# Second layer norm, router scores and weight split moved into the attention loop and the first shared-expert tiles of a graph-attention plus mixture-of-experts kernel

## The edit

For graphs 0 and 1 the norm is made by VectorE inside the attention loop, as soon as the graph's second layer is done (the inverse root by integer shift and four Newton steps, on VectorE), and TensorE transposes the rows and makes the router's logits during units 4 and 7, which prepare a unit of layer 0 and no unit. Graph 2 is normed by VectorE behind the last score, graph 3 behind the split; both are transposed, and their logits made, inside shared tiles 0 to 2. The normed rows overwrite `x_sb`, and their transposes overwrite them in turn, so the shared expert loads and transposes nothing. The sums after attention are stored to `out` graph by graph, and the shared outputs are added to them in DRAM by accumulating stores from GpSimd. The first half of the shared weights is split by ScalarE and GpSimd in unit 7, the second half by ScalarE and VectorE behind the loop. The score ring has 5 buffers and not 6. `counts` stands in shared tile 6 (after tile 2 before) and the `enter`s in tiles 9 to 12, four a tile (two a tile in tiles 7 to 14 before). The diff, cut to its core:

```diff
-    RING = 6
+    RING = 5
...
+    EARLY, LATE = (0, 1), (2, 3)
...
+        COUNTS_AT, ENTERS_AT = (6, 1), 9
...
+        NORM_IN = {4: 0, 7: 1}
...
+        NORM_TURN_AT, NORM_LOGITS_AT = (1, 3, 5, 7), (9, 10)
+        SPLIT_HIGH_AT, SPLIT_LOW_AT = 8, 12
...
+            def store_sum(g):
+
+                sp.wait_ge(x2_ready, HP * (g + 1))
+                sp.dma_start(graph_rows(out, g), x_sb[:, NC * g:NC * (g + 1), :]).then_inc(x2_out[g], 16)
+
+            def store_normal(g):
+
+                sp.wait_ge(xn_ready, NC * (g + 1))
+                sp.dma_start(graph_rows(xn_rows, g), x_sb[:, NC * g:NC * (g + 1), :]).then_inc(xn_out[g], 16)
...
-            with sp.Fori(0, TT // 4) as j:
-                for i in range(4):
-                    sp.wait_ge(xn_ready, 4 * j + i + 1)
-                    sp.dma_start(xn_rows[bass.ds((4 * j + i) * P, P), :], rows_sb[i]).then_inc(xn_out[i], 16)
-            for i in range(4):
-                sp.wait_ge(xn_out[i], 16 * (TT // 4 + 1))
-            sp.wait_ge(turned, TT + TURNS_FREE)
...
+            def first_split_low(n):
+
+                p, a, b = SPLIT_COLS[n]
+                pool.wait_ge(hi_ready, p + 1)
+                low = nc.gpsimd.tensor_tensor(split[:, WL + a:WL + b], w_stage[:, a:b], split[:, a:b].bitcast(f32), ALU.subtract)
+                if b == PIECES[p][1]:
+                    low.then_inc(lo_ready, 1)
...
-            def shared_add(t, i, nth):
-
-                pool.wait_ge(sum_copied, t + 1)
-                pool.wait_ge(tile_out[i], 16 * nth + 16)
-                pool.sem_inc(pool_waited, 1)
-                nc.gpsimd.tensor_tensor(y_sb[:, i, :], sum_sb[:], x_sb[:, bass.ds(t, 1), :].rearrange("p a d -> p (a d)"),
-                                        ALU.add).then_inc(y_ready, 1)
-
-            def shared_tile(t, i, nth, first=False):
+            def add_rows(t, i):
+
+                if t == 0:
+                    for g in range(G):
+                        pool.wait_ge(x2_out[g], 16)
+                if t < TT - 1:
+                    pool.wait_ge(sum_copied, t + 1)
+                else:
+                    pool.wait_ge(y_ready, 1)
+                nc.gpsimd.dma_start(out[t * P:(t + 1) * P, :], y_sb[:, i, :], accum_op=ALU.add).then_inc(tile_out[i], 16)
...
+            def copy_normal(g, at):
+
+                n = norm_step[g]
+                if at in NORM_TURN_AT:
+                    c = NORM_TURN_AT.index(at)
+                    act.wait_ge(prep_done, n + c + 1)
+                    act.wait_ge(xn_out[g], 16)
+                    nc.scalar.activation(tile_T(NC * g + c), prep_ps.rearrange("p (k q) -> p k q", k=KC), ACT.Copy).then_inc(prep_copied, 1)
...
+            def shared_x(t, i):
+                nc.scalar.activation(xT_hi[:, i, :, :], tile_T(t), ACT.Copy).then_inc(xT_ready, 1)
...
-            act.wait_ge(x2_ready, G * HP)
-            for u in range(SH):
-                for p, (a, b) in enumerate(PIECES):
-                    act.wait_ge(raw_in[p], 16 * (u + 1))
-                    nc.scalar.activation(split[:, 2 * u * WL + a:2 * u * WL + b], w_stage[:, u * WL + a:u * WL + b], ACT.Copy).then_inc(hi_ready, 1)
-            act.wait_ge(var2_done, 1)
-            nc.scalar.activation(rstd[:], rstd[:], ACT.Sqrt).then_inc(std2_done, 1)
...
-            def shared_x(t, i):
-                act.wait_ge(turned, TT + t + 1 + TURNS_FREE)
-                nc.scalar.activation(xT_sb, tr_ps[:, i, :, :], ACT.Copy)
-                nc.scalar.activation(xT_hi[:, i, :, :], tr_ps[:, i, :, :], ACT.Copy).then_inc(xT_ready, 1)
...
+            second_split(0)
+            act.wait_ge(x2_ready, G * HP - 1)
+            shared_silu(0)
+            second_split(1)
+            copy_late(0)
+            copy_late(1)
+            second_split(2)
+            act.wait_ge(elu_done, TILES // 8)
+            shared_hidden(0)
+            copy_late(2)
+            copy_late(3)
+            shared_silu(1)
+            shared_hidden(1)
...
+            def normal_deviation(g):
+
+                a, b = NC * g, NC * (g + 1)
+                for t in range(a, b):
+                    last = nc.vector.bn_aggr(mv[:, t, :], stats[:, t, :])
+                then(last)
+                v, y, bits = newton[:, 0, a:b], rstd[:, a:b], newton[:, 1, a:b].bitcast(i32)
+                then(nc.vector.tensor_scalar(v, mv[:, a:b, 1], EPS, None, ALU.add))
+                then(nc.vector.tensor_scalar(bits, v.bitcast(i32), 1, None, ALU.logical_shift_right))
+                then(nc.vector.tensor_scalar(y.bitcast(i32), bits, -1.0, float(0x5f3759df), ALU.mult, ALU.add))
+                for _ in range(4):
+                    w = newton[:, 1, a:b]
+                    then(nc.vector.scalar_tensor_tensor(w, y, -0.5, y, ALU.mult, ALU.mult))
+                    then(nc.vector.tensor_tensor(w, w, v, ALU.mult))
+                    then(nc.vector.scalar_tensor_tensor(y, w, 1.5, y, ALU.add, ALU.mult))
+
+            def normalize(g, c):
+
+                t = NC * g + c
+                if c == 0:
+                    dve.wait_ge(x2_out[g], 16)
+                nc.vector.tensor_scalar(x_sb[:, t, :], x_sb[:, t, :], mv[:, t, 0:1], rstd[:, t:t + 1],
+                                        ALU.subtract, ALU.mult).then_inc(xn_ready, 1)
...
+                for g in EARLY:
+                    normal_step(g, r - R * (unit_of[g, 1] + 1) - NORM_FROM)
+                if r == TILES - 1:
+                    for c in range(NC):
+                        normal_statistics(2, c)
+                    normal_deviation(2)
+                    for c in range(NC):
+                        normalize(2, c)
...
-            dve.wait_ge(x2_ready, G * HP)
-            for t in range(TT):
-                n = step(nc.vector.bn_stats(stats[:, t, :], x_sb[:, t, :]))
-            after(n)
-            for t in range(TT):
-                n = step(nc.vector.bn_aggr(mv[:, t, :], stats[:, t, :]))
-            after(n)
-            nc.vector.tensor_scalar(rstd[:], mv[:, :, 1], EPS, None, ALU.add).then_inc(var2_done, 1)
-            dve.wait_ge(std2_done, 1)
-            after(step(nc.vector.reciprocal(rstd[:], rstd[:])))
-            with dve.Fori(0, TT // 4) as j:
-                for i in range(4):
-                    t = 4 * j + i
-                    dve.wait_ge(turned, t - 3 + TURNS_FREE)
-                    dve.wait_ge(xn_out[i], 16 * j + 16)
-                    nc.vector.tensor_scalar(rows_sb[i], x_sb[:, bass.ds(t, 1), :].rearrange("p a d -> p (a d)"),
-                                            mv[:, bass.ds(t, 1), 0:1].rearrange("p a d -> p (a d)"),
-                                            rstd[:, bass.ds(t, 1)], ALU.subtract, ALU.mult).then_inc(xn_ready, 1)
+            for p, (a, b) in enumerate(PIECES):
+                dve.wait_ge(hi_ready, PARTS + p + 1)
+                nc.vector.tensor_tensor(split[:, 3 * WL + a:3 * WL + b], w_stage[:, WL + a:WL + b],
+                                        split[:, 2 * WL + a:2 * WL + b].bitcast(f32), ALU.subtract).then_inc(lo_ready, 1)
+            for c in range(NC):
+                normal_statistics(3, c)
+            normal_deviation(3)
+            for c in range(NC):
+                normalize(3, c)
...
+            def logits(t, bank, n):
+                for k in range(KC):
+                    last = nc.tensor.matmul(f_ps[:, bank, n * E:(n + 1) * E], tile_T(t)[:, k, :], gate_sb[:, k, :],
+                                            start=(k == 0), stop=(k == KC - 1))
+                return last
...
+            def normal(g, at):
+
+                n = norm_step[g]
+                if at in NORM_TURN_AT:
+                    c = NORM_TURN_AT.index(at)
+                    t = NC * g + c
+                    pe.wait_ge(xn_ready, t + 1)
+                    bank_free(n + c)
+                    for k in range(KC):
+                        last = nc.tensor.transpose(prep_ps[:, k * P:(k + 1) * P], x_sb[:, t, k * P:(k + 1) * P], ident[:])
+                    last.then_inc(prep_done, 1)
...
-            pe.wait_ge(x2_ready, HP * G)
-
-
-            pe.wait_ge(gate_in, 16)
...
-            with pe.Fori(0, TT // 4) as j:
-                for i in range(0, 4, 2):
-                    for n in range(2):
-                        turn_tile(4 * j + i + n, i + n)
-                    for n in range(2):
-                        tile_logits(4 * j + i + n, n, j, i + n)
...
+            def between(t, u):
+
+                if t in (1, 2):
+                    for n in range(2):
+                        (late_turn, late_logit)[t - 1](NC + 2 * u + n)
+                if (t, u) == COUNTS_AT:
+                    counts()
+                if ENTERS_AT <= t < ENTERS_AT + TT // 4:
+                    for n in range(2):
+                        tile = 4 * (t - ENTERS_AT) + 2 * u + n
+                        enter(tile, n, tile == 0, tile == TT - 1)
...
+            pe.wait_ge(value_ready, TILES // NC)
             pe.wait_ge(lo_ready, PARTS)
```

(100 more changed lines are left out.)

233 lines of the change are left out of this document (130 added, 103 removed).

## The program it belongs to

```python
    x = x + _L0_xattn_ref(ctx_512, _layernorm(x, axis=-1), W0, a_self0, a_neigh0, b0, W1, a_self1, a_neigh1, b1)
    x = x + _L0_ffn_ref(_layernorm(x, axis=-1), gate_w, expert_up_w, expert_down_w, shared_up_w, shared_down_w)
    # attention, one layer, for each graph and head
    feat = jnp.einsum('nf,hfo->hno', x, W)
    e = jax.nn.leaky_relu(attn_self[:, :, None] + attn_neigh[:, None, :], 0.2)
    alpha = jax.nn.softmax(e + MASK_VAL * (1.0 - adj)[None, :, :], axis=-1)
    out = elu(jnp.einsum('hnm,hmo->hno', alpha, feat) + b[:, None, :])
    # second half, xt = the normed rows
    scores = jax.nn.softmax(xt @ gate_w.T, axis=-1)      # 2 best of 4 groups, then 4 best of 16 experts
    for e in range(E):
        out = out + cw[:, e:e + 1] * (_swiglu(xt @ expert_up_w[e].T) @ expert_down_w[e].T)
    out = out + _swiglu(xt @ shared_up_w.T) @ shared_down_w.T
```

## Baseline

| | us |
|---|---|
| median of 3 runs (1284.0 to 1292.82) | 1284.32 |
| profiled execution, its own time | 1287.09 |
| its span in the profile | 1285.4 |
| TensorE matmul busy (share of span) | 1204.2 (94%) |
| TensorE weight load busy | 1070.2 (83%) |
| VectorE busy | 789.5 (61%) |
| ScalarE busy | 583.8 (45%) |
| GpSimd busy | 676.2 (53%) |

### Its profile

One profiled execution on the slowest core, in us unless ns is written; L12 is line 12 of the kernel. 1 busy time (PEld: TensorE's weight loads), 2 busy tenths in 40 slices (PEclk: granted clock), 3 DMA queues, 4 the chain that ended last, 5 costly groups with the idle time before them and its releaser, 6 DMA issues.

```text
span 1285.4 us, 26554 instructions
## 1 busy us (share of the span) xinstructions
PE 1204.2 (94%) x7801; PEld 1070.2 (83%) x7802; DVE 789.5 (61%) x1620; ACT 583.8 (45%) x1319; POOL 676.2 (53%) x785
## 2 busy tenths in 40 slices
PE   4989999999999975799999989999999999999996
PEld 1878898799787973688889879999999899999886
DVE  5887798699776877667154625453444545445652
ACT  2566677578565673333333333332333333333431
POOL 3666567457444555145554554554554555555553
PEclk9989999999999997899999989999999999999999
DMA  7313111111111312500111016654455756656633
GB/s 196 101 42 112 33 43 51 34 43 50 35 34 34 111 35 102 193 33 33 47 36 33 33 52 202 148 146 82 92 133 142 205 144 156 143 143 151 143 75 57
DMA packets 50489, 118.29 MB, mean 92 GB/s; under 512 B 11120, under 2 KB 11632, under 8 KB 50416
## 3 DMA queue, kind: packets, MB, share of 16 engines
q1 hardware_dynamic: 33888, 78.30, 18.0%
q0 software_dynamic: 16528, 39.07, 15.9%
HBM read 89.42 MB, written 27.92 MB: 91 GB/s over the span
## 4 chain that ended last, share of the span: by engine, by line
PE 69%; DVE 8%; POOL 7%; issue 7%; ACT 4%; DMA 3%; DVEq 1%; POOLq 0%; ACTq 0%; SPq 0%
PE o_ps L1262 13%; PE o_ps L1417 8%; PE o_ps L1418 8%; PE o_ps L1419 8%; PE tr_ps L1247 7%; PE f_ps L1318 4%; PE f_ps L1434 4%; PE f_ps L1432 4%; PE f_ps L1433 4%; PE tr_ps L1407 2%; PE f_ps L1442 2%; POOL xT_lo L543 2%; DMA out_rows<-t_sb,sidx 2%; DVE attention L931 2%; POOL hid L539 1%
## 5 line engine op out<-in xcount | busy, mean ns | idle before, releaser
L1417 PE MATMUL o_ps<-split,xT_hi 128*128 (+1 forms) x848 | 286.3, 338 | 13.0 <-POOL xT_lo L543 8.2
L458 POOL TENSOR_SCALAR attention<-attention,mx 128x512 f32<-128x512 f32 x256 | 187.7, 736 | 172.0 <-DVE mx L931 169.3
L1418 PE MATMUL o_ps<-split,xT_hi 128*128 (+1 forms) x848 | 276.6, 326 | 0.0
L1419 PE MATMUL o_ps<-split,xT_lo 128*128 (+1 forms) x848 | 275.4, 325 | 0.0
L585 POOL DMA_INDIRECT out_rows<-t_sb,sidx x72 | 120.9, 1679 | 171.3 <-DVE t_sb L1187 100.1
L652 ACT ACTIVATE attention<-tr_ps 128x512 f32<-128x512 f32 x256 | 151.8, 601 | 126.6 <-PE tr_ps L1247 124.7
L920 DVE SCALAR_TENSOR_TENSOR f_ps<-f_ps,scol,t_sb 128x512 f32<-128x512 f32 x256 | 180.7, 751 | 20.8 <-ACT f_ps L645 14.9
L1417 PEld LDWEIGHTS o_ps<-split,xT_hi 128*128 128x128 f32 x848 | 161.2, 190 | 21.0 <-POOL xT_lo L543 12.3
L1247 PE MATMUL tr_ps<-ident,attention 128*128 128x128 f32 x1024 | 160.7, 281 | 11.6 <-POOL attention L458 9.2
L1418 PEld LDWEIGHTS o_ps<-split,xT_hi 128*128 128x128 f32 x848 | 161.5, 190 | 0.0
L1419 PEld LDWEIGHTS o_ps<-split,xT_lo 128*128 128x128 f32 x848 | 161.4, 190 | 0.0
(11 more groups left out here) (233 smaller groups left out, 1984.2 us busy)
## 6 DMA issues: line engine op xcount, KB each, us to landing
w_stage<-in_experts SPq DMA_DIRECT2D x36, 704.0 KB, 5.8
t_sb<-t_rows SPq DMA_DIRECT2D x64, 256.0 KB, 3.2
w_stage<-in_experts SPq DMA_DIRECT2D x18, 768.0 KB, 6.9
x_sb<-in_x SPq DMA_DIRECT2D x4, 1024.0 KB, 6.9
xg<-xn_rows SPq DMA_DIRECT2D x16, 256.0 KB, 2.6
out_rows<-t_sb SPq DMA_DIRECT2D x16, 256.0 KB, 2.0
xn_rows<-xg SPq DMA_DIRECT2D x8, 256.0 KB, 2.1
xn_rows<-t_sb SPq DMA_DIRECT2D x8, 256.0 KB, 2.1
```

Of the source, the lines that this page charges most:

```text
L458: nc.gpsimd.tensor_scalar(ring[:, r % RING, :], ring[:, r % RING, :], -1.0, mx[:, r % RING:r % RING + 1], ALU.mult, ALU.add).then_inc(shif ...
L1417: nc.tensor.matmul(o_ps[:, part, 0:I], xT_hi[:, i, k, :], hi, start=(k == 0), stop=False)
L1418: nc.tensor.matmul(o_ps[:, part, 0:I], xT_hi[:, i, k, :], lo, start=False, stop=False)
L1419: last = nc.tensor.matmul(o_ps[:, part, 0:I], xT_lo[:, i, k, :], hi, start=False, stop=(k == KC - 1))
```

## Forecast, written ahead of the run

The prediction took a serial chain between attention and shared expert to bound the kernel. It summed 1284.3 - 52 + 8 + 3 + 2 = about 1245, less some 3 for the clock: 1242 us, range 1228 to 1259.

## Measured

The kernel now needs 0.6% less time.

The changed kernel takes 1278.72 us (median of 7 runs, 1276.46 to 1281.52), the kernel before 1284.65 us beside it. The ratio is 0.994, 95% interval 0.9916 to 0.9963. The forecast was 1242 us, so some 37 us of the expected gain are missing. The profiled execution took 1278.72 us, its span is 1277.0 us.

What follows compares the result with a forecast made beforehand.

Steps and rivals of the forecast that it cites:

- The removed chain: Between last mix and first shared product: the 56.8 us serial stretch nearly all goes, start moves to about 479, gaining 52 us.
- Their units are lighter for TensorE, so I charge 8 us.: Inside the attention: early transposes, logits and VectorE's norm work with a shorter ring cost 8 us.
- the likely sum: Whole kernel: 1284.3 - 52 + 8 + 3 + 2 = about 1245 us, then 1242 with the higher clock.
- The higher clock at the start gives some 3 back.: At the start: a higher clock gives back some 3 us, taking about 1245 to 1242 us.
- 16 turns go, 9.6 us, and about 10 us of late work come, which cancels.: Shared stage: 16 transposes of 0.60 us go, eight late ones with logits come at about 10 us; no net change.
- the 3 us for start-up: First two shared tiles: start-up waits cost 3 us.
- The router's table: Routing chain beside the shared stage: logits at about 530 us, stage ending some 45 us sooner, chain should still fit.
- The denser entries: Routing chain in the shared stage: denser table entries may cost 2 us.
- The slower ending that was named: Norm and split work in in-order queues stalls all eight units 7 us each, table 15 us late: 1305 us; slower: 0.02.

Runs made afterwards that it cites:

- the version with the edits put together: Changed kernel with split's low parts later, early logits swapped, shared start reordered, gathers spread, router's exponential, counts and entries one tile sooner: 1254.46 us, ratio 0.9751.

## Afterwards

### Why the prediction was wrong

**The main cause.** The kernel came out some 37 us above the forecast: 24 us more than charged were lost inside the attention, 11 more than charged in the first shared tiles, and 3 hoped for from the clock did not come. The change moved the norm, the logits and the split into the attention, and there they lengthened the attention by 31.8 us (last mix at 506.3 instead of 474.4 us), where the forecast had charged 8 us. The largest part that an experiment isolates is an order of instructions. The attention runs in 8 units, and in the last one GpSimd, which works its program off in order, waited 19.3 us in three waits for ScalarE's halves of the weight split. The scores, which GpSimd has to shift before TensorE can transpose them, waited behind it. With GpSimd's part of the split moved six steps later, the work unchanged, the last unit took 52.5 us instead of 66.9 (in the fastest of four executions), and the kernel 1269.9 us instead of 1278.7. In a version whose early logits had their operands swapped, the same move took the last unit from 70.5 to 51.8 us and the kernel from 1280.2 to 1264.1 us.

**The removed chain was sized rightly, in part by luck.** The forecast said that the serial norm, router and split between the last mix and the first shared product cost 56.8 us and that 52 of them would go, since VectorE's norm of graph 2 would hold TensorE for 4 us. The gap shrank to 3.4 us, so 53.4 went. But the last mix itself was late: in the three versions with GpSimd's part moved and this norm left in place the gap was 6.2 to 6.8 us. The step that failed lies in what was added.

**"Their units are lighter for TensorE, so I charge 8 us."** This step failed: the cost was 31.8 us. The forecast had put the transposes and logits at about 9.6 us and then let the light units absorb part of them. The unit that took graph 0's transposes and logits grew from 47.4 to 55.6 us. Where the clock stayed up it still took 52.4 us, so the added TensorE work went into the time nearly whole: a unit that prepares little is no unit with room. The other 3 us are the clock, which fell to 1.2 GHz behind the logits at 282 us. The last unit grew by 23.9 us: 14.4 by GpSimd's wait and what followed it, for which the likely sum had no term, and 9.5 that stayed when the wait was gone. Of these 9.5, some 5 are the same transposes and logits as in the earlier unit (an estimate from its 47.4 and 52.4 us); the rest was not taken apart. The shorter ring by itself cost nothing: five buffers in the kernel before gave a ratio of 0.9995.

**"The higher clock at the start gives some 3 back."** The sign was wrong. Between 459 and 531 us the clock stood at its lower level (0.50 granted, 1.2 GHz) for 41 us in sum, most of it while TensorE had work: eight mixing products took 1.60 us instead of 0.84. Two things went ahead of falls, bursts of logits that stream 16 columns and the stops behind GpSimd. With the low parts later and the logits streaming 128 columns, the profile has no fall from 57 us to the end of the attention, and four runs lay within 1.3 us of each other (median 1264.1), where the later low parts alone had spread over 13 us. The Trainium skill, "TensorE: Matmul & The Clock Gate", Part 1, says that a hardware monitor sets the clock by how busy the engine has lately been, and blames idle gaps for the lower level; the later falls in the last unit, each behind a stop, agree with it. The falls at 282 us and at 459.5 us came without a gap of TensorE in the records ahead of them, so there the measurement goes beyond the page.

**"16 turns go, 9.6 us, and about 10 us of late work come, which cancels."** The turns, that is the transposes of the shared tiles, gave nothing back. The late transposes and logits, the low clock and the waits of the first tiles cost 13.9 us up to tile 3, where this term and the 3 us for start-up allowed 3. From tile 3 to tile 14 the two kernels need 156.9 and 156.6 us, though 6.6 us of transposes had gone from this stretch: TensorE's busy time fell by 2.5 us, since the entries of the router's table, now denser, fill part of it, and its waits for GpSimd's low part of the next rows grew from 3.9 to 5.4 us. With that part made half a tile sooner these waits were gone, a tile took 12.7 us instead of 13.8, and the kernel 1273.7 us.

**The router's table** was expected to be ready in time, from logits complete at about 530 us. The logits were complete at 564 us, so the step was right with a wrong time in it: the table was ready at 715.6 us, before the first gather at 725.9. The denser entries cost no more than the old ones: four tiles took 14.7 to 15.1 us with them, where before eight had taken 14.3 to 14.5.

**The slower ending that was named** had the right mechanism, work dropped into in-order queues, but priced it as an even 7 us on all eight units and left it out of the likely case. It struck one unit, the last, with some 14 us; the 8 us of the unit with graph 0's logits were added work and the clock.

With the order mended (split later, logits swapped, start reordered, gathers spread, the norm of graph 2 behind the last values, the rows' parts sooner) the same idea takes 1247.1 us, 0.968 of the kernel before (0.9659 to 0.9707). That this lies near the forecast of 1242 us is in part luck: it holds some 6 us from the spread gathers and about as much from the rows' parts, which the forecast had not counted.

### What to carry to other kernels

When work is moved into the shadow of a loop, its busy time is the smaller question: for each instruction put into an in-order queue ask what it waits for in that very step, and who stands behind it in the queue. If its input is made a step earlier by an engine that itself follows this queue, place it several steps later; six steps were worth 9 us here, and 16 us in the version with swapped logits. And work taken off an engine is a gain only if nothing else ends last there: taking out 16 transposes gave 0.3 us until the next engine's order was changed too.

### What the runs showed of the hardware

- **The clock fell under load.** Behind logits of 16 streamed columns it fell to 1.2 GHz in the unit that takes graph 0's rows, with PE busy for 10.00 of the 10 us around the fall, in five of six profiles; with 128 columns streamed, and the burst one step sooner, in none of five. Which property of the burst does it is not shown.
- **A VectorE operation on four columns took 4.32 us.** In the version with the edits put together it ran from 484.46 to 488.78 us and ended 0.03 us after the last of a row of GpSimd operations (486.25 + 2.50 = 488.75); the next one like it took 0.17 us. With only the split later and the logits swapped the same operation took 4.32 us again. With the split later alone, five such operations took 0.60 to 1.20 us and each ended 0.02 to 0.03 us after a GpSimd operation. The Trainium skill, "SBUF — State Buffer", section "Who interferes with whom", says that VectorE and GpSimd share a port pair as an exclusive lock, that a VectorE instruction needs it when it runs in a two-port mode, as `tensor_scalar` can, or reads two inputs from SBUF, and that the later one then blocks fully. The ends agree with such a lock; in which mode these operations ran no run shows. Small chains on VectorE beside long GpSimd operations are not as cheap as their size.
